# Scaling the unsplit expert activations on ScalarE instead of VectorE, with new order tables

## The chip, the core and the metric

The kernel runs on one core of a Trainium2 chip. The engines of a core, TensorE (PE; PEld are its weight loads), VectorE (DVE), ScalarE (ACT), GpSimd (POOL) and the DMA queues that SyncE (SP) and GpSimd feed, run their own instruction lists in order and wait for each other by semaphores. The metric is device time in microseconds (us), lower is better, shown as the median of several runs. The profile below is of one execution.

## The reference

Eight independent items, each of 384 tokens of 256 features (256 of them image tokens, 128 text), go through three layers. The essentials:

```
q, k, v = projections of x                      # image tokens only
y = sigmoid(q) * (ew @ (exp(k) * v)) / (ew @ exp(k));  h = layernorm(y @ out_w + x)
h = concat(h, txt)

xz = layernorm(h) @ W_in                        # state-space layer, inner width 512
u = silu(conv4(x_in));  delta = softplus(dt @ W_dt + b_dt)
for each of 16 states s:  H_s[t] = exp(delta * A_s) * H_s[t-1] + delta * u * B_s
y = sum over s of H_s * C_s + u * D;   h = h + layernorm(x + (y * silu(z)) @ W_out)

for loop in range(2):                           # feed-forward, 8 experts, all of them computed
    x = rmsnorm(z);  w = combine weights (softmax, 2 best groups, best expert of each)
    z = z + sum over e of w[e] * (silu(x @ w1[e]) @ w2[e])
```

## The kernel before

An item is a pipeline of stages: token mixing (`project`, `tok_exp`, `tok_kv`, `mix`, `tok_y`, `mix_out`, `tok_norm`), the state-space layer (`widen_x`, `conv`, `dbc`, `delta`, `ope`, `del`, then for each state `cast`, `db`, `decay`, `scan`, `c_times`, `sum`; last `finish`, `mamba_out`) and the feed-forward (`turn_z`, `logits`, `weigh`, then 16 experts: 8 in each of two loops). All weights stay in SBUF. The work of an engine is a list of named units: `START` once, then `PERIOD` repeated, where a suffix - or + says that a unit belongs to an item before or after the current one; `order()` turns it into the instruction list, with `FIRST = 2` as the first period. While item i is in its state loop, the experts of item i-1 run beside it, and the token mixing of item i+1 is started. No scheduler reorders anything on the chip.

The state loop: PE spreads row B_s over the partitions (`cast`, one 384-column product), DVE multiplies it with delta * u in halves (`db`), ScalarE makes the decay (`decay`, four exponentials), DVE scans each half (`scan`), GpSimd multiplies with C_s (`c_times`) and adds the result by DMA into Y (`sum`). `cast` s+1 waits for both `db` of s, as they share a bank.

An expert: `up` (two halves of 12 or 24 float16 products; each half fills two banks of HP), ScalarE's `silu` out of each bank, then `down` (three token blocks), then DVE's `add` of the weighted result to z. `up` has two banks, so it waits for the silu of two groups back. Experts with an odd number keep the hidden values in float32 and go straight to `down` (four slower products for a block). Those with an even number are split into a high and a low float16 part: silu writes HF, ScalarE writes the scaled copy `hi` (HS[0] = HF * HSCALE, float16), then `h_scale` multiplies HF by HSCALE in place, and GpSimd's `low_h` writes HS[1] = HF - HS[0]. Each of the three comes in two halves of 2 x 384 columns. `down` of that expert waits for both low parts (12 products a block). So `h_scale` runs 16 times for an item, 128 in all.

At the end of expert 7 a second loop starts: the last `add`, the squares on ScalarE, a power on GpSimd, `zn` on DVE, `turn_z` on PE, `high` on ScalarE, `low` on DVE, then `logits` and expert 8. ScalarE needs a table load (ACT_TABLE_LOAD) whenever it goes between silu, exponential and logarithm; the scaled copies need none of their own.

Of the kernel before, what the change touches and what calls it, by code (L numbers as in the profile page):

```python
# [9 lines left out]
ACT = mybir.ActivationFunctionType  # L10
ALU = mybir.AluOpType
# [21 lines left out]
NX = LOOPS * E  # L33
# [30 lines left out]
        cast.1 cast.2 y_add.0 y_add.1 cast.3 y_add.2 cast.4 y_add.3 cast.5 widen_z.3 y_add.4 cast.6 project.0+  # L64
        y_add.5 cast.7 y_add.6 project.1+ cast.8 project.2+ y_add.7 project.3+ cast.9 y_add.8 mix.0+ y_add.9
        cast.10 mix.1+ y_add.10 turn_mixed+ cast.11 mix_out+ y_add.11 cast.12 y_add.12 cast.13 turn_x2.0+
        turn_x2.1+ y_add.13 cast.14 y_add.14 cast.15 y_add.15 widen_x.0+ widen_x.1+ y_add.16 widen_x.2+
        widen_x.3+ mamba_out.0 mamba_out.1 mamba_out.2 dbc+ delta.0+ delta.1+ delta.2+ turn_z.0.0 turn_z.0.1
        delta.3+ turn_z.0.2 widen_z.0+ cast.0+ logits.0 up.0.0 up.0.1 up.1.0 up.1.1 up.2.0 down.0.0 down.0.1
        down.0.2 up.2.1 down.1.0  # L70
    """,
    "ACT": """
        tok_exp.0 tok_exp.1 tok_exp.2 ew_exp tok_exp.3 a_prep ytt x2t.0 x2t.1 tap.0 tap.1 tap.2 u.0 tap.3 u.1
        u.2 u.3 dt abs.0 abs.1 abs.2 abs.3 ex sz.0 ln sz.1 decay.0 y_init w1_split.0 decay.1 w1_split.1 decay.2
        decay.3 w1_split.2 w1_split.3 decay.4 w1_split.4 decay.5 sz.2 w1_split.5 sz.3 w1_split.6 decay.6
        tok_exp.0+ decay.7 w1_split.7 w2_split.0 tok_exp.1+ decay.8 tok_exp.2+ w2_split.2 decay.9 tok_exp.3+
# [33 lines left out]
        up.4.0-- cast.3- down.2.2-- up.4.1-- down.3.0-- cast.4- down.3.1-- up.5.0-- down.3.2-- widen_z.3-  # L110
        cast.5- down.4.0-- up.5.1-- down.4.1-- up.6.0-- cast.6- down.4.2-- down.5.0-- up.6.1-- down.5.1--
        cast.7- up.7.0-- down.5.2-- down.6.0-- project.0 down.6.1-- cast.8- up.7.1-- down.6.2-- down.7.0--
        down.7.1-- cast.9- down.7.2-- project.1 cast.10- turn_z.1.0-- turn_z.1.1-- turn_z.1.2-- project.2
        logits.1-- project.3 up.8.0-- mix.0 up.8.1-- up.9.0-- up.9.1-- mix.1 cast.11- up.10.0-- down.8.0--
# [25 lines left out]
        h_scale.2.1-- add.0.2-- add.1.0-- db.1.0- scan.1.0- db.1.1- add.1.1-- add.1.2-- scan.1.1- db.2.0-  # L140
        scan.2.0- db.2.1- add.2.0-- scan.2.1- add.2.1-- db.3.0- scan.3.0- h_scale.4.0-- db.3.1- scan.3.1-
        h_scale.4.1-- add.2.2-- add.3.0-- db.4.0- scan.4.0- db.4.1- add.3.1-- add.3.2-- scan.4.1- db.5.0-
# [38 lines left out]
def fusion_kernel(nc, x, txt, w_qkv, w_res, w_bias_t, mask_t, out_w, rows, w_in, chan, w_x, w_dt, w_out,  # L181
                  w_route, norm_w, w1, w2, ident, pick, lower, rows_c, out):
    with ExitStack() as ctx:
# [32 lines left out]
        HSCALE = sb("HSCALE", [P, 1])  # L216
# [48 lines left out]
        HF = sb("HF", [P, FB, T])  # L265
# [98 lines left out]
        hi_made, h_scaled, low_made = sem("hi_made"), sem("h_scaled"), sem("low_made")  # L364
# [258 lines left out]
        def _(act):  # L623
            a = nc.scalar
# [626 lines left out]
```

## Time and profile before

| what | value |
|---|---|
| median of 3 runs | 1713.05 us (1712.67 to 1720.95) |
| the profiled execution's own time | 1711.41 us |
| its span, first to last instruction | 1709.6 us |
| mean granted clock of TensorE | 0.953 of full |
| busy share of PE, DVE, ACT, POOL | 90, 80, 64, 50% |

The span opens with the first item's token mixing and state loop, which have no experts beside them (to about 200 us); then one item follows the other in rounds of some 193 us; from about 1514 us, after the last scan, the experts of the last item run alone. Busy shares are means over all of that. The view of waits tells for each engine whose instruction ended its idle time; time that an engine spends idle costs only where that engine sets the pace.

### The profile page before, as it was taken

What the parts mean: (1) busy time and instruction counts of PE and PEld (TensorE: products, weight loads), DVE (VectorE), ACT (ScalarE), POOL (GpSimd) and SP (SyncE); (2) the same over time, 40 slices, a digit from 0 to 9 for tenths busy, and PEclk for the clock granted to TensorE, in tenths of its full rate; (3) what the DMA queues carried; (4) which work ended last, traced back from release to release, by engine and by line L of the source; (5) the groups of instructions that cost most, each with busy time, mean ns of one, the idle gap of its engine ahead of it and who ended that gap; (6) DMA issues with size and microseconds to landing.
All of it is one profiled execution on the core that took longest, in us unless ns stands there. A gap on an engine that the chain in (4) does not pass through costs nothing. (4 is left out here: it accounts for less than half of the span.)

```text
span 1709.6 us, 24171 instructions
## 1 busy us (share of the span) xinstructions
PE 1531.2 (90%) x8696; PEld 1078.4 (63%) x8696; DVE 1369.0 (80%) x2117; ACT 1097.9 (64%) x1727; POOL 855.6 (50%) x490
## 2 busy tenths in 40 slices
PE   6476789999989999899989999999989999789989
PEld 4243456666766666666766666666766676567767
DVE  5999779897999779897899779997999779864232
ACT  1783288665976489665986389665976388653342
POOL 0196237562665437562676427562675427662121
PEclk7798899899989999899999999899989999999999
DMA  7231016450463315550463316550463306540000
GB/s 271 85 110 55 16 24 139 102 107 21 93 142 77 70 31 128 115 107 21 91 145 81 66 28 134 113 107 21 93 142 74 67 20 136 117 100 10 1 1 10
DMA packets 46148, 139.62 MB, mean 82 GB/s; under 512 B 5690, under 2 KB 26684, under 8 KB 45900
## 3 DMA queue, kind: packets, MB, share of 16 engines
q0 software_dynamic: 16128, 88.09, 26.1%
q1 hardware_dynamic: 29900, 49.99, 9.4%
q8 instruction: 69, 1.13, 0.3%
q14 instruction: 51, 0.42, 0.1%
HBM read 46.44 MB, written 3.54 MB: 29 GB/s over the span
## 5 line engine op out<-in xcount | busy, mean ns | idle before, releaser
L440 PE MATMUL YP<-W,HH 128*128 128x256 f16 (+1 forms) x3840 | 628.4, 315 | 7.3 <-POOL HH L1168 5.5
L440 PEld LDWEIGHTS YP<-W,HH 128*128 128x128 f16 (+1 forms) x3840 | 509.5, 135 | 98.1 <-POOL HH L1168 12.0
L440 PE MATMUL HP<-ZNT,W 128*128 128x384 f16 x3072 | 552.6, 332 | 11.4 <-ACT HF L738 9.5
L1129 POOL TENSOR_TENSOR ST<-ST,CB 128x1536 f32<-128x1536 f32 x128 | 449.4, 3511 | 94.9 <-DVE ST L939 94.3
L939 DVE TENSOR_TENSOR_SCAN ST<-DA,MP 128x768 f32<-128x768 f32 x256 | 448.1, 1751 | 19.8 <-ACT DA L712 5.1
L1168 POOL TENSOR_TENSOR HH<-HF,HH 128x768 f16<-128x768 f32 x128 | 218.0, 1730 | 461.1 <-DVE HF L1011 461.1
L440 PEld LDWEIGHTS HP<-ZNT,W 128*128 128x128 f16 x3072 | 301.2, 99 | 227.1 <-issue 29.9
L712 ACT ACTIVATE DA<-DEL,CHAN 128x383 f32<-128x383 f32 x512 | 270.7, 602 | 51.3 <-DVE ST L939 50.5
L926 DVE TENSOR_TENSOR MP<-DU,MP 128x768 f32<-128x768 f32 x256 | 245.1, 957 | 15.6 <-PE MP L440 3.6
L738 ACT ACTIVATE HH<-HP,UNSCALE 128x384 f32<-128x384 f32 x256 | 142.6, 578 | 169.5 <-PE HP L440 88.0
L1058 DVE SCALAR_TENSOR_TENSOR Z<-YP,COMB,Z 128x256 f32<-128x256 f32 x384 | 166.9, 475 | 82.1 <-PE YP L440 81.3
L738 ACT ACTIVATE HF<-HP,UNSCALE 128x384 f32<-128x384 f32 x256 | 142.9, 577 | 72.9 <-PE HP L440 71.8
L1138 POOL DMA_DIRECT2D U<-ST x112 | 99.9, 892 | 83.6 <-DMA U<-ST 66.5
L1011 DVE TENSOR_SCALAR HF<-HF,HSCALE 128x768 f32<-128x768 f32 x128 | 96.7, 766 | 53.0 <-ACT HH L747 53.0
L747 ACT ACTIVATE HH<-HF,HSCALE 128x768 f16<-128x768 f32 x128 | 119.8, 936 | 19.2 <-PE YP L440 15.9
L738 ACT ACT_TABLE_LOAD x86 | 110.3, 1283 | 16.7 <-PE YP L440 15.3
L440 PE MATMUL MP<-X2T,WIN 128*128 128x384 f32 x244 | 92.3, 508 | 7.6 <-ACT SZ L697 4.5
L440 PE MATMUL MP<-BC,PICK 128*128 128x384 bf16 x128 | 43.5, 340 | 52.3 <-DVE MP L926 52.3
L712 ACT ACT_TABLE_LOAD x66 | 84.7, 1283 | 1.2
L440 PEld LDWEIGHTS MP<-X2T,WIN 128*128 128x128 f32 x244 | 45.8, 196 | 35.7 <-ACT SZ L697 6.4
L865 DVE SCALAR_TENSOR_TENSOR ST<-MP,CHAN,ST 128x383 f32<-128x383 f32 (+2 forms) x87 | 52.3, 614 | 17.7 <-ACT ST L663 15.6
L440 PEld LDWEIGHTS MP<-BC,PICK 128*128 128x128 bf16 x128 | 13.0, 102 | 79.7 <-DVE MP L926 74.0
(205 smaller groups left out, 1330.2 us busy)
## 6 DMA issues: line engine op xcount, KB each, us to landing
U<-ST POOLq DMA_DIRECT2D x112, 768.0 KB, 6.2
CB<-rows_c SPq DMA_DIRECT2D x128, 192.0 KB, 3.1
HH<-in_w SPq DMA_DIRECT2D x24, 512.0 KB, 4.7
out_h<-Z SPq DMA_DIRECT2D x8, 384.0 KB, 2.5
X<-in_x SPq DMA_DIRECT2D x8, 256.0 KB, 3.5
W<-in_w SPq DMA_DIRECT2D x4, 512.0 KB, 9.3
H<-in_txt SPq DMA_DIRECT2D x8, 128.0 KB, 3.6
WIN<-in_w_in SPq DMA_DIRECT2D x1, 1024.0 KB, 6.8
```

The source lines that it names most:

```text
L440: return nc.tensor.matmul(out_, lhsT, rhs, start=(k == 0), stop=(k == n - 1))
L712: ins = a.activation(DA[:, n % DAS, m, 1:], DEL[:, m, 1:], ACT.Exp, scale=CHAN[:, m, C_A + s:C_A + s + 1])
L738: a.activation(to, HP[:, fb % 2, 0:T], ACT.Silu, scale=UNSCALE[:, 0:1]).then_inc(silued, 1)
L747: a.activation(HS[:, 0, own, :], HF[:, own, :], ACT.Copy, scale=HSCALE[:, 0:1]).then_inc(hi_made, 1)
L865: ins = v.scalar_tensor_tensor(out=CONV[:, m, j:], in0=xin[:, 0:T - j], scalar=CHAN[:, m, TAPS - 1 - j:TAPS - j], in1=CONV[:, m, j:], op0= ...
L926: v.tensor_tensor(DB.rearrange("p (m t) -> p m t", m=HM), DU[:, own, :], MP[:, 2, 0:T].unsqueeze(1).to_broadcast([P, HM, T]), ALU.mult).th ...
L939: v.tensor_tensor_scan(wide(ST[:, s % RING, own, :]), wide(DA[:, n % DAS, own, :]), DB, 0.0, ALU.mult, ALU.add).then_inc(scanned, 1)
L1011: v.tensor_scalar(HF[:, own, :], HF[:, own, :], HSCALE[:, 0:1], None, ALU.mult).then_inc(h_scaled, 1)
L1058: v.scalar_tensor_tensor(out=z[:, tb, :], in0=y_out(c), scalar=COMB[:, n // E, tb, n % E:n % E + 1], in1=z[:, tb, :], op0=ALU.mult, op1=AL ...
L1129: g.tensor_tensor(ST[:, s % RING], ST[:, s % RING], CB[:, n % CBS, :].unsqueeze(1).to_broadcast([P, M, T]), ALU.mult).then_inc(hc_made, 1)
L1138: g.dma_start(Y[:, :, :], ST[:, s % RING], accum_op=ALU.add).then_inc(y_summed, 16)
L1168: g.tensor_tensor(HS[:, 1, own, :], HF[:, own, :], HS[:, 0, own, :], ALU.subtract).then_inc(low_made, 1)
```

## The change

`h_scale` is taken out of DVE's list and put into ScalarE's: the tensor_scalar multiplication in place becomes an ACTIVATE Copy with the scale HSCALE, on the same data, with the same wait and the same semaphore. On ScalarE it comes after the `hi` of its half, and often after one or two further silus. All five tables are new, START and PERIOD, and the period is cut at another place of the round (it begins with DVE's `db.8` of an item rather than with `db.1`). PE has the same products in another order; DVE has 128 instructions fewer, ScalarE 128 more. The number of table loads is nearly the same.

A line of each table that shows how it is written, and the code:

```diff
 PERIOD = {
     "DVE": """
-        add.6.1-- db.8.0- scan.8.0- db.8.1- add.6.2-- add.7.0-- scan.8.1- db.9.0- add.7.1-- add.7.2-- scan.9.0-
+        db.8.0- scan.8.0- db.8.1- scan.8.1- add.6.2-- add.7.0-- db.9.0- tok_kv.0 scan.9.0- add.7.1-- add.7.2--
...
     "ACT": """
-        silu.0.3- hi.0.1- silu.1.0- silu.1.1- silu.1.2- silu.1.3- lg_exp.0- decay.0 silu.2.0- silu.2.1- hi.2.0-
+        silu.2.1- silu.2.2- silu.2.3- lg_exp.0- decay.1 hi.2.0- hi.2.1- h_scale.2.0- h_scale.2.1- decay.2 sz.1
...
@@ -745,6 +756,11 @@
                     if half == 0 and NX * i + n >= 2:
                         act.wait_ge(y_done, TB * (NX * i + n - 1))
                     a.activation(HS[:, 0, own, :], HF[:, own, :], ACT.Copy, scale=HSCALE[:, 0:1]).then_inc(hi_made, 1)
+                elif stage == "h_scale":
+                    n, half = k
+                    own = slice(2 * half, 2 * half + 2)
+                    act.wait_ge(hi_made, NX * i + n + half + 1)
+                    a.activation(HF[:, own, :], HF[:, own, :], ACT.Copy, scale=HSCALE[:, 0:1]).then_inc(h_scaled, 1)
                 elif stage == "square":
                     tb, = k
                     act.wait_ge(y_added, TB * (NX * i + E - 1) + tb + 1)
@@ -1004,11 +1020,6 @@
                                     ALU.subtract).then_inc(lg_shifted[j], 1)
                     v.tensor_tensor(micro, micro, MX[:, :, 1:].unsqueeze(3).to_broadcast([P, TB, G, EPG]),
                                     ALU.subtract).then_inc(lg_shifted[j], 1)
-                elif stage == "h_scale":
-                    n, half = k
-                    own = slice(2 * half, 2 * half + 2)
-                    dve.wait_ge(hi_made, NX * i + n + half + 1)
-                    v.tensor_scalar(HF[:, own, :], HF[:, own, :], HSCALE[:, 0:1], None, ALU.mult).then_inc(h_scaled, 1)
                 elif stage == "weigh":
                     j, = k
                     dve.wait_ge(lg_exped[j], i + 1)
```

PE, where one item's first expert loop goes over into the second, and the next item's four projections are made. Before (W by HH into YP is `down`, WQ by X a projection, BC by PICK a `cast`, IDENT by ZN `turn_z`, WR by ZNT the logits, ZNT by W `up`, EK by EWT `mix`):

```order
L440 MATMUL MP<-BC,PICK 128x384
L440 MATMUL YP<-W,HH 128x256 x4
L440 MATMUL MP<-WQ,X 128x192 x2
L440 MATMUL MP<-BC,PICK 128x384
L569 MATMUL HP<-IDENT,ZN 128x128 x6
L440 MATMUL MP<-WQ,X 128x192 x2
L440 MATMUL YP<-WR,ZNT 128x12 x18
L440 MATMUL MP<-WQ,X 128x192 x2
L440 MATMUL HP<-ZNT,W 128x384 x12
L440 MATMUL MP<-EK,EWT 128x512 x2
```

After the change:

```order
L451 MATMUL MP<-WQ,X 128x192 x2
L451 MATMUL MP<-BC,PICK 128x384
L451 MATMUL YP<-W,HH 128x256 x8
L451 MATMUL MP<-WQ,X 128x192 x4
L451 MATMUL MP<-BC,PICK 128x384
L451 MATMUL MP<-WQ,X 128x192 x2
L580 MATMUL HP<-IDENT,ZN 128x128 x6
L451 MATMUL MP<-EK,EWT 128x512 x2
L451 MATMUL YP<-WR,ZNT 128x12 x18
L451 MATMUL HP<-ZNT,W 128x384 x12
```

The first projection now has two of the three blocks of `down` 7 behind it instead of a longer piece of expert work, the second and third stand before the logits together with the fourth, and `mix.0` has come ahead of the logits.

DVE at the same place. Before (L1058 is `add`, L939 `scan`, L926 `db`, L814 `tok_kv`, L981 `zn`):

```order
L926 TENSOR_TENSOR MP<-DU,MP 128x768
L1058 SCALAR_TENSOR_TENSOR Z<-YP,COMB,Z 128x256 x2
L939 SCALAR_TENSOR_TENSOR ST<-DA,MP 128x768
L814 TENSOR_TENSOR EK<-EK,MP 128x128
L926 TENSOR_TENSOR MP<-DU,MP 128x768
L981 TENSOR_SCALAR ZN<-Z,RMS 128x256 x3
L814 TENSOR_TENSOR EK<-EK,MP 128x128
L939 SCALAR_TENSOR_TENSOR ST<-DA,MP 128x768
L992 TENSOR_TENSOR ZNT<-HP,ZNT 128x768
```

After the change (L1069 is `add`, L955 `scan`, L942 `db`, L830 `tok_kv`, L997 `zn`, L1008 `low`):

```order
L942 TENSOR_TENSOR MP<-DU,MP 128x768
L830 TENSOR_TENSOR EK<-EK,MP 128x128
L955 SCALAR_TENSOR_TENSOR ST<-DA,MP 128x768
L1069 SCALAR_TENSOR_TENSOR Z<-YP,COMB,Z 128x256 x2
L830 TENSOR_TENSOR EK<-EK,MP 128x128
L942 TENSOR_TENSOR MP<-DU,MP 128x768
L830 TENSOR_TENSOR EK<-EK,MP 128x128
L997 TENSOR_SCALAR ZN<-Z,RMS 128x256 x3
L955 SCALAR_TENSOR_TENSOR ST<-DA,MP 128x768
L830 TENSOR_TENSOR EK<-EK,MP 128x128
L1008 TENSOR_TENSOR ZNT<-HP,ZNT 128x768
```

The first `tok_kv` has moved from behind the scan and both adds to a place ahead of them; the fourth stands behind a scan.

ScalarE, at the first experts of an item in the middle of the run. Before (L738 is silu, L747 `hi`, L723 the logits' exponential, L712 `decay`, L697 the gate `sz`):

```order
L738 ACTIVATE HH<-HP,UNSCALE 128x384 x4
L723 ACT_TABLE_LOAD
L723 ACTIVATE PR<-LG 128x36
L712 ACTIVATE DA<-DEL,CHAN 128x383 x4
L738 ACT_TABLE_LOAD
L738 ACTIVATE HF<-HP,UNSCALE 128x384 x2
L747 ACTIVATE HH<-HF,HSCALE 128x768
L738 ACTIVATE HF<-HP,UNSCALE 128x384 x2
L747 ACTIVATE HH<-HF,HSCALE 128x768
L697 ACTIVATE SZ<-MP 128x384
L712 ACT_TABLE_LOAD
L712 ACTIVATE DA<-DEL,CHAN 128x383 x8
```

After the change (L749 is silu, L758 `hi`, L763 `h_scale`, L734 the logits' exponential, L723 `decay`, L708 the gate):

```order
L749 ACTIVATE HF<-HP,UNSCALE 128x384 x4
L734 ACT_TABLE_LOAD
L734 ACTIVATE PR<-LG 128x36
L723 ACTIVATE DA<-DEL,CHAN 128x383 x4
L758 ACTIVATE HH<-HF,HSCALE 128x768 x2
L763 ACTIVATE HF<-HF,HSCALE 128x768 x2
L723 ACTIVATE DA<-DEL,CHAN 128x383 x4
L708 ACT_TABLE_LOAD
L708 ACTIVATE SZ<-MP 128x384
L749 ACTIVATE HH<-HP,UNSCALE 128x384 x2
```

Where a copy stood between silus, two copies, two scalings, two decays and a gate now stand between the silus of expert 2 and the first of expert 3.

## Rows read from the trace of the kernel before

**Rows 1.** The page, part 1: busy us, share of the span, instructions
```profile
PE 1531.2 (90%) x8696; PEld 1078.4 (63%) x8696; DVE 1369.0 (80%) x2117; ACT 1097.9 (64%) x1727; POOL 855.6 (50%) x490
```
**Rows 2.** Stretches: from:to, length, busy PE, PEld, DVE, ACT, POOL, clock, DMA
```profile
781.50:974.60 193.10, 181.68 (x1072) 129.96 (x1071) 167.61 (x262) 135.22 (x213) 105.57 (x61) 0.97 0.40 87
```
**Rows 3.** PE's waits, 395.6 to 1360.8: waiter <- released by: us, times, longest
```profile
PE MP L440 <- DVE MP L926: 18.6, 18, 1.7
PE MP L440 <- DVE EK L814: 14.1, 5, 2.8
PE MP L556 <- DVE SZ L951: 6.3, 5, 2.0
PE YP L440 <- POOL HH L1168: 4.0, 5, 1.6
...
PE HP L440 <- ACT HF L738: 1.3, 5, 0.3
...
PE HP L440 <- ACT HH L738: 0.8, 5, 0.2
```
**Rows 4.** Timeline of PE: start, length, instructions [idle before <- releaser]
```profile
874.84 3.72 PE L440 MATMUL YP<-W,HH 128*128 128x256 f32 x16 [0.21 <-ACT HH L738]
...
878.56 1.89 PE L440 MATMUL YP<-W,HH 128*128 128x256 f32 x8
883.26 0.92 PE L440 MATMUL MP<-WQ,X 65*128 65x192 f32 x4 [2.81 <-DVE EK L814]
...
885.67 1.49 PE L440 MATMUL MP<-WQ,X 65*128 65x192 f32 x4
887.86 0.65 PE L440 MATMUL YP<-WR,ZNT 128*128 128x12 f16 x18 [0.70 <-DVE ZNT L992]
888.37 1.63 PE L440 MATMUL MP<-WQ,X 65*128 65x192 f32 x4
889.78 3.18 PE L440 MATMUL HP<-ZNT,W 128*128 128x384 f16 x12
892.80 1.88 PE L440 MATMUL MP<-EK,EWT 128*128 128x512 f32 x4
...
902.58 2.11 PE L440 MATMUL HP<-ZNT,W 128*128 128x384 f16 x12
```
**Rows 5.** Timeline of DVE at the same place
```profile
880.49 0.88 DVE L1058 SCALAR_TENSOR_TENSOR Z<-YP,COMB,Z 128x256 f32<-128x256 f32 x2
881.28 1.75 DVE L939 TENSOR_TENSOR_SCAN ST<-DA,MP 128x768 f32<-128x768 f32 x1
882.94 0.27 DVE L814 TENSOR_TENSOR EK<-EK,MP 128x128 f32<-128x128 f32 x1
```
**Rows 6.** Lines 1011, 747, 738 over the run: count, shortest/median/longest ns, first to last
```profile
L1011 DVE TENSOR_SCALAR HF<-HF,HSCALE x128: 595/616/2865, 228.3 to 1689.1; 128x768 f32<-128x768 f32 x128
...
L747 ACT ACTIVATE HH<-HF,HSCALE x128: 919/936/938, 222.8 to 1688.1; 128x768 f16<-128x768 f32 x128
...
L738 ACT ACTIVATE HF<-HP,UNSCALE x256: 559/580/584, 219.0 to 1687.5; 128x384 f32<-128x384 f32 x128
```
**Rows 7.** Timeline of ACT: a table load, the logits' exponential, one decay
```profile
812.89 1.28 ACT L723 ACT_TABLE_LOAD   x1
814.19 0.23 ACT L723 ACTIVATE PR<-LG 128x36 f32<-128x36 f32 x1
814.33 2.11 ACT L712 ACTIVATE DA<-DEL,CHAN 128x383 f32<-128x383 f32 x4
```
**Rows 8.** Chain of waits, last item alone: start, length on the chain, what
```profile
1585.36 1.95 PE HP L440 x12
1587.31 1.31 PE YP L440 x12
...
1612.47 1.73 PE YP L440 x8
```
**Rows 9.** Timeline of PE: a `widen_z`, and the last item's `mamba_out`
```profile
805.62 1.45 PE L440 MATMUL MP<-X2T,WIN 128*128 128x384 f32 x4
...
1533.58 3.70 PE L556 MATMUL MP<-WOUT,SZ 128*128 128x256 f32 x8 [5.42 <-DVE SZ L951]
```
**Rows 10.** Timeline of DVE near the start
```profile
60.33 1.21 DVE L1069 TENSOR_REDUCE W2MAX<-HH 128x1 f32<-128x1024 f32 x1
```

More of the change, by code:

```diff
@@ L68 @@
-        widen_x.3+ mamba_out.0 mamba_out.1 mamba_out.2 dbc+ delta.0+ delta.1+ delta.2+ turn_z.0.0 turn_z.0.1
-        delta.3+ turn_z.0.2 widen_z.0+ cast.0+ logits.0 up.0.0 up.0.1 up.1.0 up.1.1 up.2.0 down.0.0 down.0.1
-        down.0.2 up.2.1 down.1.0
+        y_add.0 cast.1 cast.2 y_add.1 cast.3 y_add.2 cast.4 y_add.3 cast.5 y_add.4 widen_z.3 cast.6 y_add.5
+        cast.7 y_add.6 cast.8 y_add.7 project.0+ cast.9 y_add.8 project.1+ cast.10 project.2+ y_add.9 project.3+
+        cast.11 mix.0+ y_add.10 y_add.11 mix.1+ cast.12 y_add.12 turn_mixed+ cast.13 mix_out+ y_add.13 cast.14
@@ new lines @@
+        turn_x2.0+ turn_x2.1+ y_add.14 cast.15 y_add.15 widen_x.0+ widen_x.1+ y_add.16 widen_x.2+ widen_x.3+
+        mamba_out.0 mamba_out.1 dbc+ mamba_out.2 delta.0+ delta.1+ delta.2+ delta.3+ widen_z.0+ cast.0+
+        widen_z.1+ widen_z.2+ turn_z.0.0 turn_z.0.1 turn_z.0.2 logits.0 up.0.0 up.0.1 cast.1+ up.1.0 up.1.1
+        cast.2+ up.2.0 up.2.1 down.0.0 down.0.1 down.0.2 down.1.0 up.3.0 down.1.1 down.1.2 cast.3+ down.2.0
+        up.3.1 down.2.1 cast.4+ down.2.2 up.4.0 down.3.0 cast.5+ down.3.1 up.4.1 down.3.2 up.5.0 cast.6+ up.5.1
@@ L71 @@
+        up.6.0 down.4.0 down.4.1 down.4.2 down.5.0 up.6.1 cast.7+ down.5.1 down.5.2 up.7.0 up.7.1 cast.8+
+        down.6.0 down.6.1
     """,
     "ACT": """
[L73 to L76, printed above, removed]
@@ L93 @@
-        zn.0.1 zn.0.2 xb.1+ xb.2+ z xb.3+ low.0 shift.0 ope+ weigh.0 del+ h_scale.0.0 h_scale.0.1 db.0.0+
-        add.0.0 add.0.1 scan.0.0+ db.0.1+ scan.0.1+ h_scale.2.0
+        tok_norm w1_max.3 tok_x2 w1_max.4 w1_max.5 w1_max.6 conv.0 conv.1 w2_max.0 conv.2 conv.3 w2_max.2
+        w1_max.7 w1_top bc xb.0 xb.1 xb.2 xb.3 ope del w2_max.4 w2_max.6 w1_scale w2_top db.0.0 scan.0.0
+        w2_scale db.0.1 scan.0.1 db.1.0 scan.1.0 db.1.1 scan.1.1 db.2.0 scan.2.0 db.2.1 scan.2.1 db.3.0 scan.3.0
+        db.3.1 scan.3.1 db.4.0 scan.4.0 db.4.1 scan.4.1 db.5.0 scan.5.0 db.5.1 scan.5.1 db.6.0 scan.6.0 db.6.1
@@ L110 @@
[L110 to L114, printed above, removed]
@@ L138 @@
+        silu.6.1- hi.6.0- h_scale.6.0- silu.6.2- silu.6.3- hi.6.1- h_scale.6.1- sz.2 decay.7 silu.7.0- silu.7.1-
+        decay.8
     """,
     "DVE": """
[L140 to L143 removed]
@@ L154 @@
-        add.13.2-- zn.0.1- zn.0.2- z- xb.1 xb.2 xb.3 low.0- add.14.0-- add.14.1-- ope del h_scale.0.0-
-        add.14.2-- add.15.0-- add.15.1-- add.15.2-- db.0.0 shift.0- h_scale.0.1- weigh.0- add.0.0- add.0.1-
-        scan.0.0 h_scale.2.0- db.0.1 scan.0.1
+        db.8.0- scan.8.0- db.8.1- scan.8.1- add.6.2-- add.7.0-- db.9.0- tok_kv.0 scan.9.0- add.7.1-- add.7.2--
+        tok_kv.1 db.9.1- tok_kv.2 zn.1.0-- zn.1.1-- zn.1.2-- scan.9.1- tok_kv.3 low.1-- db.10.0- tok_y.0
+        shift.1-- scan.10.0- tok_y.1 db.10.1- scan.10.1- db.11.0- scan.11.0- db.11.1- scan.11.1- weigh.1--
@@ L157 @@
+        db.7.0 scan.7.0 db.7.1 add.6.0- scan.7.1 add.6.1-
     """,
     "POOL": """
[L159 to L162 removed]
```

140 lines of the change are left out of this document (76 added, 64 removed).

## Prediction

> **What bounds the kernel now.** I read the busy shares first: TensorE (PE) works 1531 of 1709.6 us, 90%, VectorE (DVE) 80%, ScalarE (ACT) 64% [rows 1]. An average over stages doesn't tell which engine sets the pace, so the table by stretches came next. The middle of the run repeats with one item; a stretch from 781.5 to 974.6 is one such round of 193.1 us, in which PE works 181.7, DVE 167.6 and ACT 135.2 us [rows 2]. PE's work is the same before and after, so what the change can give lies in PE's idle time, some 11.4 us of a round, and in the stretches where its clock falls. The list of PE's waits over five rounds (395.6 to 1360.8) shows where: 18.6 us for DVE's `db` product before a `cast`, 14.1 us for DVE's `tok_kv`, 6.3 us for the gate before `mamba_out`, 4.0 us for GpSimd's low half, 1.3 + 0.8 us for ScalarE's silu [rows 3]. So DVE is released late at two places, and ScalarE costs PE next to nothing. The reader should notice that none of these lines names the instruction that is moved: `h_scale` delays PE only by standing in DVE's queue.
>
> **Change, term by term.** Each of the 128 scalings leaves DVE (median 616 ns) and comes to ScalarE, where the nearest row is the scaled copy of the same half, 936 ns [rows 6]. For one item that is 16 x 0.936 = 15.0 us more on ScalarE, 135 to 150 of 193 us, and some 10 to 12 us less on DVE. ScalarE's price is bounded below by 0.58 us (a silu of half the size) and above by twice that, 1.16 us [rows 6]; I take 0.936, the row of equal shape. Neither sum lies on PE's path as a whole; five places do.
>
> (1) The turn from the first expert loop to the second, with the next item's four projections. The second projection starts 2.81 us after PE is free, because its `tok_kv` stands behind two adds and a scan [rows 4, 5]. The last product of expert 7 ends at 878.56 + 1.89 = 880.45, the first `up` of expert 8 starts at 889.78, and `mix.0` (1.88) still follows: 11.2 us for this set of work. In the new order `tok_kv.0` is ahead of the scan and `mix.0` ahead of the logits. Three bounds: the chain from the last add to the logits, 887.86 - 880.45 = 7.4 us, plus 0.5, if all else hides in it: 3.3 us saved. Three rounds of projection, exponential and product at 885.67 - 883.26 = 2.4 us, then `mix.0` and logits: 7.2 + 1.9 + 0.5 = 9.6, so 1.6 saved. And the fourth `tok_kv` late behind a scan (1.75 us), which stands just ahead of it in DVE's new order: nothing saved. I take 1.8, next to the middle case, at six items (2 to 7 are projected beside experts): -11 us, between -20 and +1.
>
> (2) The waits for `db`, 18.6 / 5 = 3.7 us an item [rows 3]. Between casts 9 and 15 six scalings go, 6 x 0.616 = 3.7 us of DVE time. But LayerNorm and the adds stay in that queue, and one add now waits for a product that PE does only after a cast. I take 1 us of the 3.7, six times: -6 us, between -22 and 0.
>
> (3) What ScalarE now holds up. A silu frees the bank that PE needs two groups later, so PE can't run past a ScalarE that is late. First place: between the last silu of expert 2 and the first of expert 3 stand a table load, the logits' exponential, a decay, two copies, two scalings, a decay, a table load, a gate and the silu itself: 1.28 + 0.23 + 2.11 + 2 x 0.94 + 2 x 0.94 + 2.11 + 1.28 + 0.58 + 0.58 = 11.9 us [rows 6, 7]. PE's work in that time, from the row of a half `up` (1.95), a split product (1.31 a block) and an unsplit one (1.73) [rows 8]: 3.93 + 1.73 + 1.95 + 3.46 + 1.31 = 12.4, less the silu at its head, 0.6: 11.8. It just fits. Second place: a decay with two table loads and two silus of expert 7 (1.28 + 2.11 + 1.28 + 1.16 = 5.8) against a half `up`, a product block and a `widen_z` (1.95 + 1.31 + 1.45 = 4.7) [rows 8, 9]: 1 us late, where the order of before has a wait of 0.21 [rows 4]. +1 us at the seven items that have decays beside their experts: +7, between 0 and +20.
>
> (4) The start. Two reductions of W2 (1.21 each) now come between `del` and the first `db`; before, only one stood there [rows 10]. That is +1.3, and the first experts start perhaps 1 us later, since ScalarE does a decay and a gate before the first silu: +2, between -1 and +6.
>
> (5) The last item's gate, for which PE waits 5.42 us [rows 9]. One half `up` more (1.95) stands between the last cast and `mamba_out`: -2, between -5 and 0.
>
> Sum: -11 - 6 + 7 + 2 - 2 = -10 us on the profiled execution's 1711.4, so 1701.4. The median of the runs shown, 1713.05, is 1.6 above that execution: **1703 us**. The waits for the gate in the middle rounds (6.3 in five) and the low half's own chain I cost at nothing: a scaling that follows its copy on one engine reaches GpSimd no later than one that queued on DVE, and PE waited only 4.0 us in five rounds for that chain [rows 3]; if that cover went, it would cost about as much again.
>
> The Trainium skill, "ScalarE: Activation LUTs", section "Rules for kernel authors", speaks against the change: a multiplication should go to VectorE, not ScalarE. The two rows agree in direction, 936 against 616 ns. If each of the 128 paid its 0.32 us on the path, it would be +41 us, some 1754; I don't follow it, because ScalarE has 58 us idle in a round and PE waits 0.4 us of it for silu. Its form here is the second rival below.
>
> **Rivals.** *The turn closes and the clock holds.* In rows 4 the work after 885 runs at the lower of the clock's two levels: two projections take 1.49 and 1.63 where the first takes 0.92, and a half `up` 3.18 where 2.11 is usual, about 2.4 us an item. If term 1 gave its 3.3 and this went too, 6 x 5.7 = 34 instead of 11: 1680 us. For it: the wait that precedes the fall is the one that the order attacks. Against: the rounds of 2.4 us with 0.9 of work stay. *ScalarE becomes the bound of the experts (slower).* The place is the first one of term 3, where 11.9 stands against 11.8; a decay that waits for its scan there delays four scalings and copies, then silu, then `up`. If ScalarE is 2 us late at both places of term 3, it costs 4 x 7 = 28, the cast waits of term 2 come back since scans wait for decays, and 1713 - 11 + 28 = 1730. It decides from about 2.4 us an item, where it eats terms 1 and 2. For it: 32 more instructions of 0.9 us in two items on the engine that also switches tables; against: 22% of idle time stays to it. *Nothing nets.* The wait for `tok_kv` goes and comes back as a wait for the fourth one, and DVE, relieved, waits for PE's products instead: 1713.
>
> **How the numbers follow.** The forecast has 0.48 (its own range 1696 to 1711), the clock case 0.14, ScalarE 0.23, nothing nets 0.15. Half a per cent, 1704.5 to 1721.6, is what a measurement can tell from no change. Of the forecast's 0.48 I put 0.33 under that bound and 0.15 inside; with the clock case faster has 0.47, with "nothing nets" same has 0.30, slower has ScalarE's 0.23. The range 1684 to 1726 leaves out about half of the clock case and half of ScalarE's.
>
> **What would show it.** Term 1: the wait for `tok_kv` gone from PE's list (14.1 in five rounds now under 4), and up.8 starting some 9 us after the last product. Term 2: waits for `db` around 13 in five rounds. Term 3: waits of PE for silu up from 2.1 to some 7 in five rounds; over 12 means the ScalarE rival. ScalarE near 150, DVE near 157 us a round, the round 190 or 191 us. Wrong would be a `h_scale` much over 1 us on ScalarE, a round over 195, or a first half of the run more than 6 us later.

## The result, and the profile after

The changed kernel takes **1731.3 us** (median; 1730.53 to 1734.24), the kernel before 1713.67 in the same comparison: a ratio of 1.010, 95% interval 1.0079 to 1.012. It is 1% slower. The forecast was 1703 (1684 to 1726), faster. The time falls within 1.3 us of the rival "ScalarE becomes the bound", 1730; the experiments show that this agreement is mostly luck, since 22.6 us come back while ScalarE's work stays.

The page's first part for the changed kernel, in a span of 1728.7 us:

```profile
PE 1532.5 (89%) x8696; PEld 1067.1 (62%) x8696; DVE 1339.7 (77%) x1989; ACT 1208.6 (70%) x1857; POOL 849.2 (49%) x490
```

Against [rows 1] PE has the same work, ACT 111 us more, DVE only 29 us less, though 96.7 us of scalings left it. The span grew by 19.1 us, from one `mamba_out` to the next: 4.5 to the first, 2.6 less in the next item, 8.7 more in the five equal rounds after that, 2.6 more in the last state loop, 6.0 more in the last item's experts. One of the rounds, and the last item's experts, in the table by stretches:

```profile
970.72:1165.12 194.40, 179.72 (x1071) 127.24 (x1071) 166.16 (x244) 148.81 (x229) 104.46 (x61) 0.99 0.41 86
1546.69:1728.70 182.01, 168.49 (x1060) 125.32 (x1060) 43.93 (x133) 78.57 (x118) 33.44 (x25) 0.97 0.02 5
```

Against [rows 2]: PE's granted clock is even higher (0.99 for 0.97) and PE works 2 us less, yet the round is longer; PE idles 14.7 us for 11.4. ACT stands at 148.8, as forecast. DVE stands at 166.2 where 157 were forecast. PE's waits over the same five rounds (387.5 to 1359.7):

```profile
PE YP L451 <- DVE Z L1069: 14.0, 10, 1.4
PE YP L451 <- ACT HH L749: 13.0, 10, 1.4
PE MP L502 <- DVE EK L868: 12.6, 5, 2.5
PE MP L451 <- DVE EK L830: 11.8, 14, 1.2
PE MP L451 <- DVE MP L942: 11.0, 20, 0.8
PE MP L451 <- DVE BC L903: 5.2, 5, 1.0
```

Against [rows 3], the waits for `db` (L942) fell from 18.6 to 11.0, those for the gate from 6.3 to 0.8, and those for GpSimd's low half are gone. Three are new or larger: `add` (L1069) from 3.3 to 14.0, silu (L749) from 3.3 (the 2.1 of [rows 3] and a line of 1.2 left out there) to 13.0, and `tok_x2` (L868), for which PE had not waited in these rounds, 12.6. The two lines of the kernel before that [rows 3] does not show:

```profile
PE YP L440 <- DVE Z L1058: 3.3, 5, 0.7
PE YP L440 <- ACT HH L738: 1.2, 3, 0.5
```

The reason for L868 is in the timelines of DVE and then GpSimd. First the logits' weights, then `tok_x2`:

```profile
916.08 0.21 DVE L1038 TENSOR_TENSOR RK<-RK,LOWER 128x48 f32<-128x48 f32 x1
916.21 4.25 DVE L1039 TENSOR_TENSOR TOP<-PR 128x12 f32<-128x12 f32 x1
920.49 0.21 DVE L1040 TENSOR_TENSOR RK<-RK 128x48 f32<-128x48 f32 x1
...
932.34 1.74 DVE L955 TENSOR_TENSOR_SCAN ST<-DA,MP 128x768 f32<-128x768 f32 x1
934.00 4.15 DVE L868 TENSOR_SCALAR EK<-H,MV_T,RSTD 128x256 f32<-128x256 f32 x3
```

```profile
916.68 3.74 POOL L1140 TENSOR_TENSOR ST<-ST,CB 128x1536 f32<-128x1536 f32 x1
...
934.16 3.52 POOL L1140 TENSOR_TENSOR ST<-ST,CB 128x1536 f32<-128x1536 f32 x1 [2.13 <-DVE ST L955]
```

A 128x12 instruction takes 4.25 us, its neighbours 0.21. It ends at 920.46; GpSimd's `c_times` ends at 920.42. (By the rows it begins 0.47 us ahead of that product, while GpSimd issues a DMA from 916.06 on; spans on GpSimd are rough.) Three 128x256 instructions take 4.15 us, and the `c_times` beside them was released by the very scan that stands ahead of them. The two lines over the whole run (shortest/median/longest ns):

```profile
L1039 DVE TENSOR_TENSOR TOP<-PR x16: 161/165/4280, 246.9 to 1668.2; 128x12 f32<-128x12 f32 x16
L868 DVE TENSOR_SCALAR EK<-H,MV_T,RSTD x24: 384/403/3529, 34.6 to 1326.8; 128x256 f32<-128x256 f32 x24
```

Before, `tok_x2` (L852) stood ahead of its scan, and `beta` on GpSimd, which waits for `tok_x2`, ahead of `c_times`, so that in these rounds the two did not meet; once, at 157.9 in the first state loop, they did, and `tok_x2` took 3515 ns. DVE, then GpSimd, of the kernel before at that place:

```profile
924.87 1.05 DVE L852 TENSOR_SCALAR EK<-H,MV_T,RSTD 128x256 f32<-128x256 f32 x3
925.83 1.75 DVE L939 TENSOR_TENSOR_SCAN ST<-DA,MP 128x768 f32<-128x768 f32 x1
```

```profile
926.00 1.81 POOL L1122 TENSOR_TENSOR H<-H,ROW 128x768 f32<-128x768 f32 x1 [1.45 <-DVE EK L852]
927.77 3.45 POOL L1129 TENSOR_TENSOR ST<-ST,CB 128x1536 f32<-128x1536 f32 x1
```

The new tables have `scan.12.1- tok_x2` on DVE, `c_times.12- sum.12- beta` on GpSimd, and `scan.11.1- weigh.1--`.

### The profile page after: what moved, and what is told of

It is laid out like the page before. It is cut to its first block and busy times, and to the rows that moved or that the text cites. A ratio compares the mean times of both kernels' runs of the same rounds, so it can differ in the third digit from the quotient of the medians.

```text
span 1728.7 us, 24172 instructions
## 1 busy us (share of the span) xinstructions
PE 1532.5 (89%) x8696; PEld 1067.1 (62%) x8696; DVE 1339.7 (77%) x1989; ACT 1208.6 (70%) x1857; POOL 849.2 (49%) x490
## 5 line engine op out<-in xcount | busy, mean ns | idle before, releaser
L451 PE MATMUL HP<-ZNT,W 128*128 128x384 f16 x3072 | 544.6, 329 | 4.9 <-ACT HH L749 1.6
L955 DVE TENSOR_TENSOR_SCAN ST<-DA,MP 128x768 f32<-128x768 f32 x256 | 448.2, 1751 | 19.4 <-ACT DA L723 0.6
L451 PEld LDWEIGHTS HP<-ZNT,W 128*128 128x128 f16 x3072 | 295.9, 99 | 224.2 <-ACT HH L749 17.9
L1179 POOL TENSOR_TENSOR HH<-HF,HH 128x768 f16<-128x768 f32 x128 | 210.6, 1655 | 320.2 <-ACT HF L763 318.4
L723 ACT ACTIVATE DA<-DEL,CHAN 128x383 f32<-128x383 f32 x512 | 270.6, 601 | 21.5 <-DVE ST L955 20.4
L1069 DVE SCALAR_TENSOR_TENSOR Z<-YP,COMB,Z 128x256 f32<-128x256 f32 x384 | 166.1, 473 | 132.4 <-PE YP L451 131.3
L942 DVE TENSOR_TENSOR MP<-DU,MP 128x768 f32<-128x768 f32 x256 | 245.0, 957 | 21.3 <-PE MP L451 8.0
L749 ACT ACTIVATE HF<-HP,UNSCALE 128x384 f32<-128x384 f32 x256 | 144.2, 578 | 161.9 <-PE HP L451 157.8
L749 ACT ACTIVATE HH<-HP,UNSCALE 128x384 f32<-128x384 f32 x256 | 143.0, 577 | 76.2 <-PE HP L451 74.6
L758 ACT ACTIVATE HH<-HF,HSCALE 128x768 f16<-128x768 f32 x128 | 118.7, 933 | 12.7 <-PE YP L451 9.5
L763 ACT ACTIVATE HF<-HF,HSCALE 128x768 f32<-128x768 f32 x128 | 117.9, 927 | 1.4
L451 PE MATMUL MP<-X2T,WIN 128*128 128x384 f32 x244 | 97.4, 530 | 10.8 <-ACT SZ L708 6.7
L881 DVE SCALAR_TENSOR_TENSOR ST<-MP,CHAN,ST 128x383 f32<-128x383 f32 (+2 forms) x87 | 52.3, 614 | 10.2 <-ACT ST L674 7.9
L1035 DVE TENSOR_TENSOR RK<-PR 128x48 f32<-128x48 f32 x16 | 4.3, 269 | 62.9 <-ACT PR L734 62.7
```

What stands on the lines that cost most here:

```text
L451: return nc.tensor.matmul(out_, lhsT, rhs, start=(k == 0), stop=(k == n - 1))
L723: ins = a.activation(DA[:, n % DAS, m, 1:], DEL[:, m, 1:], ACT.Exp, scale=CHAN[:, m, C_A + s:C_A + s + 1])
L749: a.activation(to, HP[:, fb % 2, 0:T], ACT.Silu, scale=UNSCALE[:, 0:1]).then_inc(silued, 1)
L758: a.activation(HS[:, 0, own, :], HF[:, own, :], ACT.Copy, scale=HSCALE[:, 0:1]).then_inc(hi_made, 1)
L763: a.activation(HF[:, own, :], HF[:, own, :], ACT.Copy, scale=HSCALE[:, 0:1]).then_inc(h_scaled, 1)
L881: ins = v.scalar_tensor_tensor(out=CONV[:, m, j:], in0=xin[:, 0:T - j], scalar=CHAN[:, m, TAPS - 1 - j:TAPS - j], in1=CONV[:, m, j:], op0= ...
```

## The experiments

Two theories. **A**, the second rival: ScalarE's added 15 us a round hold PE up. **L**: the new order puts small DVE instructions beside GpSimd products, where they stand until the product ends, and DVE's chain then holds PE up. (On the first four runs L had no name yet; their theory B was "the order, whatever the engine".)

**Less time for the scaling, on either engine.**

```diff
-a.activation(HF[:, own, :], HF[:, own, :], ACT.Copy, ...)      # after; before: the tensor_scalar likewise
+a.activation(HF[:, own, 0:24], HF[:, own, 0:24], ACT.Copy, ...)
```

> The changed kernel, with each scaling on ScalarE cut to 24 of its 384 columns, which leaves the rest unscaled: the instruction and its waits stay, some 0.7 us of 0.93 go. Theory A: 15 us or more come back, 1708 to 1716 us. Theory B: under 6 us come back, 1725 to 1731 us.

> The kernel before, with each scaling on VectorE cut to 24 of 384 columns, which leaves the rest unscaled: what relieving VectorE alone is worth in the old order, with nothing added to ScalarE. My term 2 and the turn say 8 to 15 us less (1698 to 1706); if VectorE isn't what PE waits for in sum, under 4 us (1709 to 1713).

After, cut: 1730.76, ratio to before 1.0102 (1.0077 to 1.0127): nothing came back. Before, cut: 1707.34, ratio 0.9965 (0.9948 to 0.9981), 6 us less and between the two ranges; the cut scaling still stood up to 2427 ns, and DVE's round fell only from 167.6 to 163.2, so this is not all that DVE's relief is worth. The round of the cut changed kernel, to be read beside the 194.40 above:

```profile
974.61:1169.27 194.66, 182.01 (x1072) 130.19 (x1072) 166.74 (x244) 140.03 (x231) 104.62 (x61) 0.97 0.40 86
```

ACT has 9 us less, and the round is the same to 0.3 us. That does not show that ScalarE's time cost nothing. PE's work in the round grew by 2.3 us, 179.7 to 182.0, at a granted clock of 0.97 for 0.99, so PE idles 12.7 us of it for 14.7; over the whole span (1730.6 us, for 1728.7) PE works 19.0 us longer and idles 17.1 us less:

```profile
PE 1551.5 (90%) x8696; PEld 1087.8 (63%) x8696; DVE 1342.6 (78%) x1989; ACT 1137.7 (66%) x1857; POOL 849.0 (49%) x490
```

All six runs have a lower mean clock than any run of the changed kernel (0.942 to 0.950, for 0.954 to 0.961). A slower PE may also wait less, so how much the cut alone gave back is not shown by this run. The wait for silu had passed the 12 us that I had named as the rival's sign. Of its 13.0 us, 10.4 stayed, so most of it isn't the scalings', and the wait for `add` grew:

```profile
PE YP L451 <- DVE Z L1069: 20.4, 10, 2.7
PE YP L451 <- ACT HH L749: 10.4, 9, 1.2
```

At its larger place the wait for silu follows a decay between two table loads:

```profile
877.73 1.28 ACT L723 ACT_TABLE_LOAD   x1
879.03 2.13 ACT L723 ACTIVATE DA<-DEL,CHAN 128x383 f32<-128x383 f32 x4
881.18 1.28 ACT L749 ACT_TABLE_LOAD   x1
882.47 1.05 ACT L749 ACTIVATE HH<-HP,UNSCALE 128x384 f32<-128x384 f32 x2
```

```profile
883.58 1.99 PE L451 MATMUL YP<-W,HH 128*128 128x256 f32 x8 [1.39 <-ACT HH L749]
```

**The engine alone, the order alone.**

```diff
 engine_only, old "ACT":   -... hi.4.0-- silu.4.2-- ...
                           +... hi.4.0-- h_scale.4.0-- silu.4.2-- ...
 order_only, new "DVE":    -... scan.10.0- tok_y.1 db.10.1- scan.10.1- ...
   (ACT without h_scale)   +... scan.10.0- h_scale.8.0-- tok_y.1 db.10.1- h_scale.8.1-- scan.10.1- ...
```

> The old order tables; only the 128 scalings move, each to ScalarE directly behind the copy of its half. Theory A: 0.94 us more in front of the silu that follows each copy, 1722 to 1735 us. Theory B: PE stays covered, 1709 to 1716 us, since VectorE's relief shortens the waits for db and tok_kv by about as much as silu loses.

> The new order tables, with the 128 scalings back on VectorE, each put into VectorE's list where its copy was ready in the trace after the change. Theory A (ScalarE's added work is what costs; the order itself gains): 1700 to 1708 us. Theory B (the remade order loses by itself: the late start, tok_x2 ahead of PE's transposes, adds that hold PE's banks): 1724 to 1735 us. VectorE's load would again be about 168 us a round.

Engine alone: 1748.99, ratio 1.0205 (1.0179 to 1.0232). Order alone: 1819.71, ratio 1.0621 (1.0595 to 1.0647). In the old order the scaling sits ahead of a silu, and PE's waits for silu in five rounds rise from 3.3 to some 18.6 us, those for `db` from 18.6 to 26.0: there theory A holds, and the run is 14 us above even its range. The second figure misses both theories by far. My places for the scalings are part of it: DVE waits 16.0 us in five rounds for copies that weren't ready, and a scaling stands up to 3906 ns beside GpSimd. It shows that the new order has no room on DVE, not what the order costs.

**GpSimd out of the way.**

```diff
-g.tensor_tensor(ST[:, s % RING], ST[:, s % RING], CB[...].to_broadcast([P, M, T]), ALU.mult)...
+g.tensor_tensor(ST[:, s % RING, :, 0:24], ST[:, s % RING, :, 0:24], CB[..., 0:24].to_broadcast([P, M, 24]), ALU.mult)...
```

> The changed kernel with GpSimd's product with C cut to 24 of 384 columns, which leaves the rest out: GpSimd hardly runs beside VectorE. Theory L: VectorE loses its 59 us of lengthened instructions in five rounds, its busy time falls to some 155 us a round and the run to 1690 to 1710 us. Theory A: ScalarE is untouched, 1724 to 1732 us.

> The kernel before with the same cut of GpSimd's product: here only 29 us of lengthened instructions go in five rounds, so theory L expects about half the gain that the changed kernel has from the cut, 1700 to 1708 us, and less distance between the two kernels (under 8 us instead of 18). If the order itself costs the 18 us, the distance stays at 14 to 20 us.

After: 1676.35, ratio 0.9789 (0.9765 to 0.9814). Before: 1672.11, ratio 0.9759 (0.9738 to 0.9781). The two kernels, 17.6 us apart, are now 4.2 apart, with ScalarE's work untouched. Both gained more than I expected (55 and 41 us), and the second is three quarters of the first where theory L expected half; the cut also shortens the way to the sum, and the two weren't told apart. `tok_x2` keeps its place behind the scan here, but it no longer stands, and PE's waits in five rounds have no line for it. That speaks for the stall, and not the place, as what PE waited for. DVE's round is near the 157 of the forecast:

```profile
L868 DVE TENSOR_SCALAR EK<-H,MV_T,RSTD x24: 384/404/479, 35.0 to 1277.4; 128x256 f32<-128x256 f32 x24
```

```profile
935.31:1123.48 188.17, 179.02 (x1071) 127.46 (x1071) 156.50 (x244) 148.75 (x229) 55.82 (x61) 0.99 0.42 89
```

**Two units moved by one place, and one of them alone.**

```diff
 after_swap, "DVE" of the changed kernel (swap_x2: the second line only)
-... scan.11.1- weigh.1-- ...
+... weigh.1-- scan.11.1- ...
-... scan.12.1- tok_x2 ...
+... tok_x2 scan.12.1- ...
```

> The changed kernel with two units of VectorE moved by one place: weigh.1 ahead of scan.11.1 and tok_x2 ahead of scan.12.1. Theory L (small VectorE instructions that start beside a GpSimd product stand until it ends, and the new order puts them right behind the scan that releases such a product): the 4.25 us of weigh.1's L1039 and the 4.1 us of tok_x2's L868 go back to about 0.2 and 1.1, PE's wait of 2.5 us for tok_x2 goes, and 3 to 5 us of a round: 1700 to 1715 us. Theory A (ScalarE's load): nothing changes, 1727 to 1733 us.

> The changed kernel with only tok_x2 moved ahead of scan.12.1 (weigh.1 stays behind scan.11.1). The two moves together gave back 22 us. If each gives by what its stall measures (3.0 us of tok_x2, 4.1 of weigh.1, which now waits 1.7 for its exponential): 10 to 14 us back, 1717 to 1722 us. If one of them alone was on PE's path, as PE's wait of 2.5 us for tok_x2 says: 1709 to 1713 us.

Both: **1708.73**, ratio 0.9973 (0.9959 to 0.9987): 22.6 us back, with ScalarE's list untouched. `tok_x2` alone: 1714.81, ratio 1.0011 (0.9994 to 1.0029), 16.5 of them, between the two ranges. The shorter of the two stalls is worth more; PE waits for `tok_x2` itself. Between the two traces PE idles the same (177.5 us, with both 176.9) and works 10.2 us less with both, at a mean clock of 0.959 for 0.952, so the part of `weigh.1` doesn't show as a wait of PE. With both, the page's first part, `tok_x2` and the round:

```profile
PE 1527.7 (90%) x8696; PEld 1065.9 (63%) x8696; DVE 1291.4 (76%) x1989; ACT 1207.3 (71%) x1857; POOL 848.1 (50%) x490
```

```profile
L868 DVE TENSOR_SCALAR EK<-H,MV_T,RSTD x24: 403/407/414, 34.4 to 1303.8; 128x256 f32<-128x256 f32 x24
```

```profile
955.73:1146.14 190.41, 179.31 (x1070) 127.51 (x1071) 158.95 (x244) 148.67 (x230) 104.33 (x61) 0.99 0.41 88
```

DVE works 159.0 and the round is 190.4: the 157 and the 190 to 191 that were forecast for it. A third stall of the kind stays, L1019 in `shift`, in seven of its 16 executions (in the kernel before the same line, L1003, took at most 1657 ns). No run moved it, and what it costs is not known. In the kernel with both units moved:

```profile
L1019 DVE TENSOR_TENSOR LG<-LG,MX x16: 170/171/3091, 228.7 to 1629.0; 128x12 f32<-128x12 f32 x16
```

**The same stall put into the kernel before.**

```diff
 before_stall, tables of before
-"DVE":  ... tok_x2 scan.12.1- ...        "POOL": ... pow2 beta c_times.12- sum.12- ...
+"DVE":  ... scan.12.1- tok_x2 ...        "POOL": ... pow2 c_times.12- sum.12- beta ...
```

> The kernel before, with two moves: VectorE's tok_x2 from ahead of scan.12.1 to behind it, and GpSimd's beta from ahead of c_times.12 to behind it, as the new tables have both. tok_x2 then starts beside the product that scan.12.1 releases. Theory L: its three instructions take some 4 us instead of 1.1, and the run becomes 8 to 18 us slower, 1720 to 1731 us. If the stall only matters in the new order: 1710 to 1716 us.

1734.48, ratio 1.0130 (1.0103 to 1.0157): 20 us slower, a little over the 8 to 18 expected, with the engine of the scaling as before. Not all of it is the stall: the edit also puts `tok_x2` behind a scan of 1.74 us and `beta` behind `c_times`, and of the 21.1 us by which the trace's span grew PE works 8.8 and idles 12.3. DVE at the place, and PE's longest wait in five rounds:

```profile
940.21 4.14 DVE L852 TENSOR_SCALAR EK<-H,MV_T,RSTD 128x256 f32<-128x256 f32 x3
```

```profile
PE MP L491 <- DVE EK L852: 21.0, 5, 4.2
```

**ScalarE's time once the two stalls are gone.** The edits of after_swap and after_cut together.

> The changed kernel with both units moved, and each scaling on ScalarE cut to 24 of 384 columns, which leaves the rest unscaled. Theory A in its weak form (ScalarE's 15 us a round cost something once VectorE no longer stands): 6 to 14 us less than with the full scaling, 1695 to 1703 us. If the path avoids ScalarE, as the trace with the stalls says: within 4 us, 1705 to 1712 us.

1695.18, ratio 0.9903 (0.9873 to 0.9934): 13.5 us less than after_swap, with four runs between 1689.82 and 1700.24. The page's first part:

```profile
PE 1528.7 (91%) x8696; PEld 1070.5 (63%) x8696; DVE 1288.2 (76%) x1989; ACT 1137.7 (67%) x1857; POOL 848.5 (50%) x490
```

Here PE's work is the same to 1.0 us (1528.7 for 1527.7) and its idle time 17.6 us less (spans of 1704.6 and 1688.0 us), so theory A was not wrong in kind: the 0.6 us that the cut takes off each scaling cost some 13 to 18 us in this order. Behind the stalls the same cut gave 0.5. Two explanations are left for that: the stalls were in front of ScalarE's cost, or the lower clock of that run took back what the cut gave. No run tells them apart.

**Term 1 by itself.**

```diff
 before_turn, "DVE" of before
-... db.9.0- add.7.1-- add.7.2-- scan.9.0- tok_kv.0 db.9.1- ...
+... tok_kv.0 db.9.0- add.7.1-- add.7.2-- scan.9.0- db.9.1- ...
```

> The kernel before with one unit moved: tok_kv.0 ahead of db.9.0 instead of behind scan.9.0. Term 1 by itself: the wait of 2.81 us at the second projection goes, and the rest of the turn is as it was. By the term (2.8 of PE's idle time, six times, less what tok_kv.1 to .3 then cost): 1698 to 1706 us. If the turn's own chain from the last add to the logits sets its length, as the second bound of term 1 says: 1709 to 1714 us.

1713.87, ratio 1.0009 (0.9994 to 1.0025): no gain. PE's timeline, to be read beside [rows 4]:

```profile
885.45 0.81 PE L440 MATMUL MP<-WQ,X 65*128 65x192 f32 x4
889.32 0.50 PE L440 MATMUL MP<-BC,PICK 128*128 128x384 bf16 x1 [3.05 <-DVE MP L926]
```

The projection starts at once, and the next `cast` waits 3.05 us for `db`. In five rounds the 14.1 us for `tok_kv` are gone, and the waits for `db` are 32.3 where they were 18.6:

```profile
PE MP L440 <- DVE MP L926: 32.3, 22, 3.1
```

The wait changed its name: DVE's chain of `db` and scan sets the pace there.

**The start as before, and a few scalings back on DVE.**

```diff
 after_fix = after_swap with the start's order of before:
-"SP" ... w1_again.0 w2_load.4 w2_load.6     "DVE" conv.0 conv.1 w2_max.0 conv.2 conv.3 w2_max.2 ... del w2_max.4 w2_max.6
+"SP" ... w2_load.4 w2_load.6 w1_again.0     "DVE" conv.0 ... conv.3 w2_max.0 w2_max.2 w2_max.4 ... w2_max.6 ope del
 after_mix = after_fix with h_scale.6 and h_scale.14 on DVE
```

> The changed kernel with weigh.1 and tok_x2 moved (1708.7 us), and the start as before: the four convolutions in one piece, W2's third maximum ahead of bc, its fourth ahead of ope, and its loads ahead of the second load of W1. Term 4: the first scan comes 3.5 to 4.1 us sooner, 1703 to 1706 us. If the first item's state loop takes it up again: 1707 to 1710 us.

> As after_fix, with 4 of an item's 16 scalings back on VectorE (experts 6 and 14, where ScalarE's table loads and decays follow; a semaphore of their own counts them). If ScalarE's cost sits in these places: 3 to 8 us less than after_fix. If a scaling costs VectorE's chain as much as ScalarE's: within 2 us of after_fix, or slower, above all where it stands beside a GpSimd product.

After_fix: **1707.01**, ratio 0.9961 (0.9945 to 0.9976), the best form of the changed kernel, 0.4% under the kernel before; it lies at the edge of the second range. Its first scan starts at 74.27, for 76.64 in the changed kernel and 72.50 before; against after_swap the gain is 1.7 us, within what the two runs' spreads overlap, so the start's full price isn't shown. After_mix: 1734.14, ratio 1.0117 (1.0092 to 1.0142), 27 us worse than after_fix. Four scalings of 16 suffice. Between the two traces PE's idle time grows by 11.3 us and its work by 16.6, at a mean clock of 0.947 for 0.956. In five rounds DVE waits 12.3 us, in seven waits, for copies, and PE waits 12.6 us for `bc`, ahead of which one of them was put (5.2 in after_swap). Which of the four costs most wasn't tried.

**The scaling saved altogether.** DVE makes the low half in one instruction, so nothing is scaled in place and GpSimd has no `low_h`.

```diff
 stt_dve, tables of before without low_h; best: also the move of before_turn
-v.tensor_scalar(HF[:, own, :], HF[:, own, :], HSCALE[:, 0:1], None, ALU.mult).then_inc(h_scaled, 1)
+v.scalar_tensor_tensor(out=HS[:, 1, own, :], in0=HF[:, own, :], scalar=HSCALE[:, 0:1],
+                       in1=HS[:, 0, own, :], op0=ALU.mult, op1=ALU.subtract).then_inc(low_made, 1)
```

> The old order; VectorE makes the low half in one instruction (HF times HSCALE minus the high half, to float16) at the place where it scaled, and GpSimd's low half is gone. VectorE's 616 ns become some 0.95 us, GpSimd loses 26 us a round, and down gets its low half about 1.6 us sooner. Theory L: fewer GpSimd instructions beside VectorE, 1704 to 1712 us. If VectorE's added 5 us a round count in full: 1718 to 1730 us.

> The old order, the low half made by VectorE in one instruction (no scaling, no low half on GpSimd), and tok_kv.0 moved as in before_turn. If both gains add: 6 us and what before_turn gives, 1693 to 1702 us. If the turn's chain decides: 1704 to 1709 us.

1706.90, ratio 0.9964 (0.9948 to 0.9981); with `tok_kv.0` moved, 1712.92, ratio 1.0005 (0.9988 to 1.0022). The single instruction (median 1011 ns) is worth as much as the whole repaired change. The move takes it back, outside both of its ranges. Between the two traces PE's idle time is the same (176.3 and 175.8 us) and its work 4.8 us more, at a mean clock of 0.952 and 0.949; why the clock differs stays open.

## Why the prediction was wrong

The step that failed is in its second paragraph: "some 10 to 12 us less on DVE", and with it "Neither sum lies on PE's path as a whole; five places do". DVE's round lost 1.5 us ([rows 2], 167.6 to 166.2), and 2.2 on the average of the five rounds (841.8 to 831.0 in all). In these the scalings' 60.6 us left, but `tok_x2` grew by 15.5 us, L1039 by 20.4 and L1019 by 9.1. I took DVE's work as a sum of usual durations and read the new order only for who waits for whom; that an instruction's own duration depends on what GpSimd does beside it was not in the sum. So two places where PE now waits, `tok_x2` (12.6 us in five rounds) and `add` (14.0 for 3.3), were put at nothing. The sign was in [rows 6]: the scaling took 595 to 2865 ns for one shape. after_swap, before_stall and the pool cuts show the stalls as a cause that is large enough for the whole loss: remove two of them and 22.6 us return, add one to the kernel before and 20 us go.

Term 3 was too small besides: +7, where ScalarE's time costs 13.5 us once the two stalls are gone, with a third of each scaling still there. The gains of the sum are borne out in total: without the two stalls and with the cut scalings the kernel is at 1695.18, 18.5 us under the kernel before.

The Trainium skill, page "SBUF — State Buffer", section "Who interferes with whom", states a mechanism: DVE and GpSimd share a pair of SBUF ports, a DVE instruction with two SBUF inputs contends for it with a GpSimd instruction that reads SBUF, a `tensor_scalar` in a two-port mode contends too, and the one that comes second stands until the other is done. The trace agrees: 4280 for 161 ns in L1039, 3529 for 384 in L868, while `db`, whose second input is in PSUM, took 940 to 964 ns over the run, and the scan, likewise, 1732 to 1756.

The terms one by one.

PE's timeline at the turn, which answers to [rows 4], and the last `mamba_out`, to [rows 9]:

```profile
886.23 3.62 PE L451 MATMUL YP<-W,HH 128*128 128x256 f32 x16
889.68 0.81 PE L451 MATMUL MP<-WQ,X 65*128 65x192 f32 x4
891.35 0.92 PE L451 MATMUL MP<-WQ,X 65*128 65x192 f32 x4 [0.86 <-DVE EK L830]
...
895.88 3.51 PE L451 MATMUL MP<-EK,EWT 128*128 128x512 f32 x4 [1.18 <-DVE EK L830]
899.23 0.60 PE L451 MATMUL YP<-WR,ZNT 128*128 128x12 f16 x18
899.69 1.62 PE L451 MATMUL HP<-ZNT,W 128*128 128x384 f16 x9
...
1546.69 1.72 PE L567 MATMUL MP<-WOUT,SZ 128*128 128x256 f32 x5 [4.28 <-DVE SZ L967]
```

- **Term 1**, -1.8 an item. The turn behaves so: from the end of expert 7's last product, 886.23 + 3.62 = 889.85, to the first `up` at 899.69 are 9.8 us, with `mix.0` in them, for 11.2. But before_turn shows that such a local gain needn't reach the end. The sign "tok_kv under 4" failed: 14.1 in 5 waits became 11.8 in 14.
- **Term 2**, -6 in six items: -7.6 in five. Right as a row of the trace; that it is a net gain isn't shown, since in before_turn such a wait came back under another name.
- **Term 3**, +7, "over 12 means the ScalarE rival": the wait grew by 9.7 in five rounds, with 1.39 us at the second place, for 1 forecast, and none at the first, which "just fits". A place that I hadn't listed, where expert 15's silu follows two table loads, took 1.22. But the sign did not mean the rival: after_cut left 10.4 of the 13.0. ScalarE's price came by other waits.
- **Term 4**, +2 (-1 to +6): the first scan at 72.50 before and 76.64 after, +4.1. In its range. Such starts scatter: 72.50 to 74.55 in the eight traces with the kernel before's start on DVE, 76.22 to 77.63 in the seven with the new one. The two reductions behind `del` are there, as one row of 2.34; that of [rows 10] stood ahead of `ope`:

```profile
71.39 2.34 DVE L1080 TENSOR_REDUCE W2MAX<-HH 128x1 f32<-128x1024 f32 x2
```

- **Term 5**, -2: the wait of [rows 9] went from 5.42 to 4.28. But what follows grew by 6.0: PE works 2.7 us more there, for 12 more instructions (half an `up`) that the second item has less, and PE waits for GpSimd's low half, which I had costed at nothing:

```profile
PE YP L451 <- POOL HH L1179: 3.4, 3, 1.3
```

  The scaling comes after two silus there, not straight after its copy, as I had assumed.

Of the three signs named as "wrong" none came: the scaling took 0.93 us, the round 194.4, and the last `mamba_out` of the first half began 4.4 us later (771.57 before, 776.01 after).

Of the rivals, the second hit time and sign, and is part of the cause at most. It has ScalarE 2 us late at both places of term 3; the trace has 1.39 us at one and none at the other, and the 22.6 us of the stalls were not in its sum. The cost that it names is there, 13.5 us for two thirds of each scaling, but with it alone, in after_swap, the kernel is not slower than before. The first came true in part: in five rounds PE's work fell from 907.0 to 899.3 us at a granted clock of 0.99 for 0.97, 1.5 of the 2.4 us an item that it named. With two stalls taken out the kernel is on the forecast's side, at 1708.7, inside the likeliest case's range; the sum there hides 16 us gained from the first `mamba_out` to the last and 11 lost at both ends.

## What to carry to other kernels

When an order is remade, ask of each VectorE instruction with all its operands in SBUF what GpSimd runs at that moment: here one that stood right behind the scan that releases a GpSimd product of 3.5 us lost 3.1 us beside it. A duration whose shortest and longest differ severalfold for one shape is the hint in the profile. And a forecast time, or a wait, that comes out as predicted doesn't prove its mechanism: cut the suspected cost by itself. Where nothing comes back, set PE's work and its idle time apart before calling the cost absent: the same cut gave 0.5 us with the stalls and 13.5 without, and in the first case PE idled 17.1 us less and worked 19.0 us longer at a lower granted clock.

## What the runs showed of the hardware

GpSimd may be held up too: its product took 3.74 us beside DVE's L1039 and 3.52 beside `tok_x2`, 3.43 us where only `db` and scans ran beside it. The scaled copy in place cost ScalarE as much as the copy to float16, 927 and 933 ns on average, and with 48 of 768 columns (after_cut, the second row) still 324:

```profile
L763 ACT ACTIVATE HF<-HF,HSCALE x128: 918/925/937, 233.9 to 1709.9; 128x768 f32<-128x768 f32 x128
```

```profile
L763 ACT ACTIVATE HF<-HF,HSCALE x128: 317/324/335, 234.7 to 1711.8; 128x48 f32<-128x48 f32 x128
```
